# Two narrow attentions: values ahead of the output projection, VectorE's first maximum ahead of the low half of the output, stacked high halves sent ahead

## The chip, the cores and the metric

The kernel runs on one core of one Trainium2 chip. The metric is the device time of one execution in microseconds (us), here as the median of several runs. The engines are TensorE (PE in the profile; its weight loads are PEld), VectorE (DVE), ScalarE (ACT), GpSimd (POOL) and SyncE (SP), which here only issues DMAs. They run side by side, each through its own list in order, and wait for each other by semaphores.

## What is computed

Two layers on x (64 sequences of 128 tokens, width 128), each an attention over a context or over itself and then a mixture of experts. The change touches the first two attentions alone, which have 16 heads of width 8:

```python
x = x + _L0_xattn_ref(_layernorm(x, axis=-1), ctx_1024, ctx_1024, ...)
x = x + _L0_ffn_ref(_layernorm(x, axis=-1), ...)   # latent attention, then experts
x = x + _L1_xattn_ref(_layernorm(x, axis=-1), ctx_1024, ...)
x = x + _L1_ffn_ref(_layernorm(x, axis=-1), ...)

# in _L0_xattn_ref: 77 context rows as keys and values
logits = einsum('bhqd,bhkd->bhqk', query, key_) / sqrt(8)
attn = einsum('bhqk,bhkd->bhqd', softmax(logits), value)
return attn.transpose(0, 2, 1, 3).reshape(...) @ Wo + bo

# in _L0_ffn_ref: latent attention over the tokens themselves, causal
q = (x @ Wq.T); latent = layernorm(x @ Wdkv.T, ln_g, ln_b)
k = latent @ Wuk.T; v = latent @ Wuv.T
q = apply_rope(q); k = apply_rope(k)     # rotation by position
scores = where(causal, q k^T / sqrt(8), -inf); attn = softmax(scores) v
return attn @ Wo.T
```

## The kernel before, in words

One function, `narrow_attention`, builds both: with `latent=False` the attention over the context (tiles named a_, some 37 to 391 us of the span) and with `latent=True` the latent attention (tiles named m_, some 441 to 937 us). 64 sequences make 16 groups of four. A step is one sequence of a group (b = 0 to 3), so a stage has 64 steps. Every engine has its own list, written out by hand in a function `step`; that order is all the scheduling there is. Numbers are kept to more than 16 bits by splitting them into a high and a low half (names with h and l) and adding three products (`product`, L127 to L129).

Softmax needs the maximum of each row of scores before the exponentials. PE therefore makes the scores twice. `maxima` (L404 the mask, L409 the products) writes them with queries along the partitions, eight heads at a time, into one buffer, pM; DVE's `take_max` (L717, one for each half of the heads) reduces them. `negate` (L723) scales the maxima, PE's `max_transpose` (L416) turns them, `keep_max` (L729) copies them back. `scores` (L425 the mask, L430 the products, L438 the subtraction of the maxima) makes the scores turned, and ACT's `exps` (L568) takes the exponentials. `values` (L450, 16 products) multiplies them by the values of the step before; ACT's `keep_heads` (L574) copies the result, PE's `turn_heads` (L458) turns it, DVE's `divide` (L734, L738) divides by the sums. For the sequence before that one, `turn_output` (L463), ACT's `output_hi` (L580, L582), DVE's `output_lo` (L746, L748), PE's `project_output` (L127 to L129) and DVE's `residual` (L755) finish the output.

So in the step of sequence b the list of PE is: turn the maxima of b; a projection for the next group, if there is one in this slot; first maxima of b+1; turn the output of b-2; first half of the scores of b; project the output of b-2; values of b-1; second maxima of b+1; another projection; second half of the scores; turn the heads of b-1. DVE's list is: keep the maximum; its part of the projection; low half of the output; first maximum; residual; statistics and normalized rows for the group after next; second maximum; negation; its part of the second projection; the division.

The slots of the latent stage are, by step: q and qs (the rotated partner of q), k and ks, v and x, lat and latT. lat and latT make the latent rows of the group after next. DVE takes their mean and variance (`bn_stats` L697, `bn_aggr` L701), POOL the root (L831, L833, `latents`), and DVE normalizes (L704). The rotation: DVE multiplies by cosines and sines (L683), POOL adds (L862), ACT takes the high half (L550), POOL the low one (L866), all inside `rope` and `part`. The squares of the rows (ACT L561) go through a root of POOL (`squares`, L831 and L833) to DVE's `rms_rows` (L660), from which x of step 2 is turned (L366).

`stack`, on SP's queue, copies queries and keys of the next group into the stacked operands Qs and Ks, three rows r of each: high, high, low for the queries and high, low, high for the keys. That is 12 DMAs of 32 KB (L333) and 3 of larger size (L335). PE waits for all fifteen ahead of the first maxima of the next group's first sequence, which stand in step 3. In the kernel before, `stack` waits for the low half first and sends all rows after it.

Of the kernel before, what the change touches and what calls it, by code (L numbers as in the profile page):

```python
# [19 lines left out]
GB = 4  # L20
# [8 lines left out]
LAT = 64  # L29
# [151 lines left out]
def narrow_attention(nc, c, X, Y, latent):  # L181
# [14 lines left out]
    with ExitStack() as ctx:  # L196
# [124 lines left out]
        def stack(engine, g, p, what):  # L321

            if what == "q":
                engine.wait_ge(rope_lo, lin(g, 2, 1)) if latent else engine.wait_ge(evac, use(g, "q") + 1)
            else:
                engine.wait_ge(rope_lo, lin(g, 2, 2)) if latent else engine.wait_ge(evac, use(g, "k") + 1)
            settle(engine, c)
            wait(engine, s_ready, lin(g, 2 * GB, -2 * GB))
            settle(engine, c)
            for r in range(3):  # L330
                if what == "q":
                    for j in range(HQ):
                        engine.dma_start(Qs[32 * j + r:32 * j + 32:4, p, :, j % 2, :], (qh, qh, ql)[r][32 * j:32 * j + 32, :]).then_inc(sent, 16)  # L333
                else:
                    engine.dma_start(Ks[r:P:4, p, :, :GB * NK], (kh, kl, kh)[r][:, :GB * NK]).then_inc(sent, 16)  # L335
# [21 lines left out]
        def _(pe):  # L357
# [128 lines left out]
            def step(g, p, b, nxt, nxt2):  # L486
# [13 lines left out]
                scores(g, p, b, 0)  # L500
                if two:
                    project_output(*two)
                if before:
                    values(gp, pp, bp)
# [119 lines left out]
        def _(dve):  # L624
# [38 lines left out]
            def part(what, g, p):  # L663
# [30 lines left out]
                elif what == "lat":  # L694
                    dve.wait_ge(used, u + 1)
                    for b in range(GB):
                        dve.bn_stats(lstats[:, b, :], pP[:, b * LAT:(b + 1) * LAT]).then_inc(lat_st, 1)  # L697
                    for b in range(GB):
                        dve.wait_ge(lat_st, lin(g, GB, b + 1))
                        settle(dve, c)  # L700
                        dve.bn_aggr(laggr[:, b, :], lstats[:, b, :]).then_inc(lat_agg, 1)  # L701
                    dve.wait_ge(lat_rstd, lin(g, 1, 1))
                    for b in range(GB):
                        ts = dve.tensor_scalar(latn[:, b, :], pP[:, b * LAT:(b + 1) * LAT], laggr[:, b, 0:1],  # L704
                                               lrstd[:, b:b + 1], ALU.subtract, ALU.mult)
                    ts.then_inc(evac, 1)
                elif what == "latT":
                    dve.wait_ge(used, u + 1)
                    wait(dve, lat_lo, lin(g, 1, 0))
                    dve.tensor_scalar(lt, pP[:LAT, :TG], SM("lg", LAT), SM("lb", LAT), ALU.mult,  # L710
                                      ALU.add).then_inc(evac, 1)

# [45 lines left out]
            def begin():  # L758
# [4 lines left out]
                for what, k in start:  # L763
# [7 lines left out]
                    if what == "latT" and k:  # L771
                        take_max((None, 0), 0, 0)
                    part(what, (None, k), k)
# [7 lines left out]
            def step(g, p, b, nxt, nxt2):  # L781
# [7 lines left out]
                if what:  # L789
                    part(what, gw, (p + far) % 2)  # L790
                if two:
                    output_lo(*two)
                if more:
                    take_max(gn, bn, 0)
                if two:
                    residual(*two)
# [4 lines left out]
                if latent and b == 2 and nxt2:  # L801
                    rms_rows(shift(g, 2))
                if more:
# [21 lines left out]
        def _(pool):  # L825
# [31 lines left out]
            def rope(what, g):  # L857
                if what in ("qs", "ks"):
# [3 lines left out]
                    pool.tensor_tensor(t1[:, k, :], t1[:, k, :], t2[:, k, :], ALU.add).then_inc(rope_sum, 1)  # L862
                    pool.wait_ge(rope_sum, lin(g, 2, 1 + k))
# [22 lines left out]
            def step(g, p, b, nxt, nxt2):  # L886
                if b == 0 and nxt2:
                    rows(shift(g, 2))
                for half_ in (0, 1):
                    what, gw, far = slot(b, half_, g, nxt, nxt2)  # L890
                    if what:
                        rope(what, gw)
                if b == 1 and nxt2:
                    squares(shift(g, 2))
# [1960 lines left out]
```

## Time and profile before

| what | us |
|---|---|
| median of 3 runs | 1976.58 |
| lowest and highest run | 1973.33, 1977.42 |
| span of the profiled execution | 1970.2 |
| PE busy in it | 1504.9 (76%) |
| DVE busy | 1354.8 (69%) |
| ACT busy | 1174.0 (60%) |
| POOL busy | 791.4 (40%) |

The span runs from the first to the last instruction of the profiled execution; the time of a run also holds what lies around it. Busy shares are means over stages with different limits. To judge an order of work one reads a stage: the windows give the busy time of each engine in it, the waits say who stood for whom, and the timeline shows each engine's instructions in order of time. A timeline row gives the start and the duration in us, the engine, the line of the kernel, the operation, what it writes and reads, and how many instructions were merged; brackets hold the idle time of the engine before it and who ended that.

### The profile page before, as it was taken

The numbers are of one execution on the slowest core, as the hardware profiler recorded it, in microseconds if no ns is written. First come the engines' busy times: TensorE is split into PE (matmuls) and PEld (weight loads), VectorE is DVE, ScalarE is ACT, GpSimd is POOL, SyncE is SP. The second block draws the span as 40 slices with busy tenths as digits, with TensorE's granted clock in tenths as the row PEclk, the third lists the DMA queues.
The fourth block names the chain that finished last, engine by engine and source line by source line (L and its number), as shares of the span: only waits on it lengthen the run. The fifth ranks groups of instructions, "written<-read, shape, count | busy, mean of one in ns | idle before, by whom it ended". The sixth has DMA issues, their size and how long they took to land. (4 is left out here: it accounts for less than half of the span.)

```text
span 1970.2 us, 63623 instructions
## 1 busy us (share of the span) xinstructions
PE 1504.9 (76%) x22193; PEld 1114.2 (57%) x22194; DVE 1354.8 (69%) x3761; ACT 1174.0 (60%) x2992; POOL 791.4 (40%) x836
## 2 busy tenths in 40 slices
PE   3888888838878887878324995888888886699991
PEld 2666666515555555556223782666666665587780
DVE  4778777548777777776553664778788876566665
ACT  2666666615444544445423993987888784477770
POOL 1000000023232322221584562447766666776661
PEclk9999999959999999999556996999999897799995
DMA  2222121000010100010012221001111000233227
GB/s 81 61 59 66 57 60 48 25 17 31 21 34 19 34 20 33 19 33 18 27 42 74 77 67 48 23 23 45 45 33 36 30 31 31 79 92 103 74 75 258
DMA packets 119870, 100.93 MB, mean 51 GB/s; under 512 B 18355, under 2 KB 111030, under 8 KB 119632
## 3 DMA queue, kind: packets, MB, share of 16 engines
q1 hardware_dynamic: 97712, 67.62, 11.8%
q0 software_dynamic: 12928, 25.60, 3.7%
q10 hardware_dynamic: 8992, 4.47, 0.8%
q8 instruction: 159, 2.61, 0.5%
q14 instruction: 79, 0.65, 0.1%
HBM read 43.30 MB, written 32.96 MB: 39 GB/s over the span
## 5 line engine op out<-in xcount | busy, mean ns | idle before, releaser
L2623 POOL DMA_INDIRECT e_back<-e_out_rows,e_G x142 | 150.2, 1057 | 73.1 <-issue 51.1
L1584 ACT ACTIVATE w_weights<-w_pS,w_ng 128x77 f32<-128x77 f32 x512 | 157.9, 339 | 25.5 <-DVE w_ng L1682 25.3
L717 DVE TENSOR_REDUCE m_mx<-m_pM 128x8 f32<-128x1024 f32 x128 | 155.5, 1215 | 22.5 <-PE m_pM L409 22.2
L568 ACT ACTIVATE m_PT<-m_pS 128x1024 f32<-128x1024 f32 x128 | 130.4, 1019 | 59.4 <-PE m_pS L438 58.1
L1192 POOL DMA_INDIRECT e_rows<-re_R,re_index x128 | 128.9, 1007 | 63.5 <-issue 38.8
L568 ACT ACTIVATE a_PT<-a_pS 77x1024 f32<-77x1024 f32 x128 | 130.5, 1019 | 29.3 <-PE a_pS L438 25.3
L2644 DVE TENSOR_TENSOR e_gl<-e_g,e_gh 128x512 f16<-128x512 f32 x142 | 98.3, 692 | 58.6 <-ACT e_g L2599 54.6
L831 POOL TENSOR_SCALAR a_var<-a_aggr 128x4 f32<-128x4 f32 x16 | 3.1, 193 | 307.2 <-DVE a_aggr L643 307.2
L717 DVE TENSOR_REDUCE a_mx<-a_pM 128x8 f32<-128x616 f32 x128 | 101.3, 792 | 34.2 <-PE a_pM L409 34.2
L1804 POOL TENSOR_TENSOR w_weights<-w_weights,w_rec 128x616 f32<-128x616 f32 x64 | 77.9, 1217 | 107.1 <-DVE w_rec L1686 106.8
L1584 ACT ACTIVATION_READ_ACCUMULATOR w_weights<-w_pS,w_ng 128x1 f32 x512 | 113.5, 222 | 0.0
L2596 ACT ACTIVATE e_gh<-e_pU 128x512 f16<-128x512 f32 x142 | 84.8, 597 | 46.0 <-PE e_pU L129 45.9
L127 PE MATMUL e_pL<-YW,e_gh 128*128 x568 | 109.2, 221 | 2.2 <-DVE e_gl L2644 1.8
L128 PE MATMUL e_pL<-YW,e_gh 128*128 x568 | 103.8, 221 | 0.0
L129 PE MATMUL e_pL<-YW,e_gl 128*128 x568 | 102.9, 220 | 0.0
L2227 POOL DMA_INDIRECT e_back<-e_out_rows,e_G x70 | 71.9, 1027 | 63.2 <-DVE e_out_rows L2378 49.0
L2599 ACT ACTIVATE e_g<-e_pU 128x512 f32<-128x512 f32 x142 | 84.2, 593 | 0.0
L2366 DVE TENSOR_TENSOR e_gl<-e_g,e_gh 128x512 f16<-128x512 f32 x70 | 49.2, 703 | 48.0 <-ACT e_g L2162 45.2
L1464 PE MATMUL w_pW<-ident,w_weights 128*77 128x128 f32 x512 | 72.1, 287 | 12.2 <-POOL w_weights L1804 12.2
L127 PE MATMUL e_pU<-e_TH,YW 128*128 128x256 f16 x284 | 78.7, 277 | 1.4 <-DVE e_TL L2636 1.0
L128 PE MATMUL e_pU<-e_TL,YW 128*128 128x256 f16 x284 | 78.5, 276 | 0.0
L129 PE MATMUL e_pU<-e_TH,YW 128*128 128x256 f16 x284 | 78.5, 276 | 0.0
(401 smaller groups left out, 5688.8 us busy)
## 6 DMA issues: line engine op xcount, KB each, us to landing
e_G<-e_rows SPq DMA_DIRECT2D x106, 132.0 KB, 2.3
e_B<-e_back SPq DMA_DIRECT2D x16, 512.0 KB, 6.9
X<-in_x SPq DMA_DIRECT2D x16, 256.0 KB, 3.0
Qs<-a_qh SPq DMA_DIRECT2D x128, 32.0 KB
Qs<-m_qh SPq DMA_DIRECT2D x128, 32.0 KB
Ks<-m_kh SPq DMA_DIRECT2D x32, 128.0 KB
YW<-e_back SPq DMA_DIRECT2D x16, 256.0 KB, 3.2
w_stage<-in_late SPq DMA_DIRECT2D x16, 256.0 KB
```

The lines of the kernel that those rows point to most:

```text
L127: pe.matmul(out, lh, rh, start=first, stop=False, **kw)
L128: pe.matmul(out, lh, rl, start=False, stop=False, **kw)
L129: return pe.matmul(out, ll, rh, start=False, stop=last, **kw)
L568: act.activation(PT[:NK, b % 2, 8 * half:8 * half + 8, :], pS[:NK, :, :], ACT.Exp, scale=float(1.0 / np.sqrt(HD))).then_inc(exp_done, 1)
L717: dve.tensor_reduce(out=mx[:, 8 * half:8 * half + 8], in_=pM[:, :, :NK], op=ALU.max, axis=AX.X).then_inc(m_max, 1)
L1192: pool.indirect_dma_start(out=self.rows_dram, out_offset=bass.IndirectOffsetOnAxis(ap=self.index[:, q, b, r:r + 1], axis=0), in_=self.R[:, ...
L1584: ac = act.activation(weights[:, b % 2, n, :], pS[:, n // HB, n % HB, :KC], ACT.Exp, bias=ng[:, b % 2, n:n + 1], scale=float(WD) ** -0.5, ...
L1804: pool.tensor_tensor(weights[:, b % 2], weights[:, b % 2], rec[:, b % 2].rearrange("p (h o) -> p h o", o=1).to_broadcast([P, WH_, KC]), AL ...
L2596: act.activation(gh[:, u], pU[:, u], ACT.Gelu).then_inc(hi, 1)
L2599: act.activation(g32[:, half], pU[:, u], ACT.Gelu).then_inc(full, 1)
L2623: pool.indirect_dma_start(out=back, out_offset=bass.IndirectOffsetOnAxis(ap=G[:, r, s, D:D + 1].bitcast(I32), axis=0), in_=out_rows[:, r, ...
L2644: dve.tensor_tensor(gl[:, u], g32[:, half], gh[:, u], ALU.subtract).then_inc(lo, 1)
```

## The change

Five places of `narrow_attention` are changed; all operations stay, and no buffer is added.

- SP: `stack` waits for the scores that free its buffer and for the high half, sends the rows that hold high halves, waits for the low half, and sends the rest.
- PE: `values` of the sequence before stands ahead of `project_output`.
- DVE: the first `take_max` stands ahead of `output_lo`, and `residual` behind the statistics and rows of the group after next.
- DVE, slot lat: the statistics (`latent_stats`) are a function of their own, in the old place; the normalization that needs POOL's root comes after the first maximum and the low half of the output.
- POOL: `squares` stands inside `rope` of ks, between the addition and the low half.

```diff
--- before.py
+++ after.py
@@ -320,14 +320,18 @@
 
         def stack(engine, g, p, what):
 
-            if what == "q":
-                engine.wait_ge(rope_lo, lin(g, 2, 1)) if latent else engine.wait_ge(evac, use(g, "q") + 1)
-            else:
-                engine.wait_ge(rope_lo, lin(g, 2, 2)) if latent else engine.wait_ge(evac, use(g, "k") + 1)
-            settle(engine, c)
             wait(engine, s_ready, lin(g, 2 * GB, -2 * GB))
             settle(engine, c)
-            for r in range(3):
+            engine.wait_ge(hi_made, hi_count(g, what + "s" if latent else what))
+            settle(engine, c)
+            lows = {"q": 2, "k": 1}
+            for r in (0, 3 - lows[what], lows[what]):
+                if r == lows[what]:
+                    if what == "q":
+                        engine.wait_ge(rope_lo, lin(g, 2, 1)) if latent else engine.wait_ge(evac, use(g, "q") + 1)
+                    else:
+                        engine.wait_ge(rope_lo, lin(g, 2, 2)) if latent else engine.wait_ge(evac, use(g, "k") + 1)
+                    settle(engine, c)
                 if what == "q":
                     for j in range(HQ):
                         engine.dma_start(Qs[32 * j + r:32 * j + 32:4, p, :, j % 2, :], (qh, qh, ql)[r][32 * j:32 * j + 32, :]).then_inc(sent, 16)
@@ -498,10 +502,10 @@
                 if two:
                     turn_output(*two)
                 scores(g, p, b, 0)
+                if before:
+                    values(gp, pp, bp)
                 if two:
                     project_output(*two)
-                if before:
-                    values(gp, pp, bp)
                 if more:
                     maxima(pn, bn, 1, gn)
                 what, gw, far = slot(b, 1, g, nxt, nxt2)
@@ -692,13 +696,6 @@
                                              pP[:NK, b * P:(b + 1) * P].rearrange("k (h d) -> k h d", h=H))
                     cp.then_inc(evac, 1)
                 elif what == "lat":
-                    dve.wait_ge(used, u + 1)
-                    for b in range(GB):
-                        dve.bn_stats(lstats[:, b, :], pP[:, b * LAT:(b + 1) * LAT]).then_inc(lat_st, 1)
-                    for b in range(GB):
-                        dve.wait_ge(lat_st, lin(g, GB, b + 1))
-                        settle(dve, c)
-                        dve.bn_aggr(laggr[:, b, :], lstats[:, b, :]).then_inc(lat_agg, 1)
                     dve.wait_ge(lat_rstd, lin(g, 1, 1))
                     for b in range(GB):
                         ts = dve.tensor_scalar(latn[:, b, :], pP[:, b * LAT:(b + 1) * LAT], laggr[:, b, 0:1],
@@ -709,6 +706,15 @@
                     wait(dve, lat_lo, lin(g, 1, 0))
                     dve.tensor_scalar(lt, pP[:LAT, :TG], SM("lg", LAT), SM("lb", LAT), ALU.mult,
                                       ALU.add).then_inc(evac, 1)
+
+            def latent_stats(g):
+                dve.wait_ge(used, use(g, "lat") + 1)
+                for b in range(GB):
+                    dve.bn_stats(lstats[:, b, :], pP[:, b * LAT:(b + 1) * LAT]).then_inc(lat_st, 1)
+                for b in range(GB):
+                    dve.wait_ge(lat_st, lin(g, GB, b + 1))
+                    settle(dve, c)
+                    dve.bn_aggr(laggr[:, b, :], lstats[:, b, :]).then_inc(lat_agg, 1)
 
             def take_max(g, b, half):
                 dve.wait_ge(m_ready, lin(g, 2 * GB, 2 * b + half + 1))
@@ -770,6 +776,8 @@
                         rms_rows((None, k))
                     if what == "latT" and k:
                         take_max((None, 0), 0, 0)
+                    if what == "lat":
+                        latent_stats((None, k))
                     part(what, (None, k), k)
                     if what == "latT" and k == 0:
                         norm_rows((None, 1))
@@ -786,20 +794,24 @@
                 two = earlier(g, b, 2)
                 keep_max(g, b)
                 what, gw, far = slot(b, 0, g, nxt, nxt2)
-                if what:
+                if what == "lat":
+                    latent_stats(gw)
+                elif what:
                     part(what, gw, (p + far) % 2)
-                if two:
-                    output_lo(*two)
                 if more:
                     take_max(gn, bn, 0)
                 if two:
-                    residual(*two)
+                    output_lo(*two)
+                if what == "lat":
+                    part(what, gw, (p + far) % 2)
                 if b == 0 and nxt2:
                     norm_stats(shift(g, 2))
                 if b == 1 and nxt2:
                     norm_rows(shift(g, 2))
                 if latent and b == 2 and nxt2:
                     rms_rows(shift(g, 2))
+                if two:
+                    residual(*two)
                 if more:
                     take_max(gn, bn, 1)
                     negate(gn, bn)
@@ -854,12 +866,14 @@
                 root(g, lambda: pool.wait_ge(lat_agg, lin(g, GB, GB)), own_count(g, "lat"), laggr[:, :, 1], lrstd[:],
                      1.0, LN_EPS, lvar[:], lat_rstd)
 
-            def rope(what, g):
+            def rope(what, g, between=None):
                 if what in ("qs", "ks"):
                     k = 0 if what == "qs" else 1
                     hi, lo = (qh, ql) if what == "qs" else (kh, kl)
                     pool.wait_ge(evac, use(g, what) + 1)
                     pool.tensor_tensor(t1[:, k, :], t1[:, k, :], t2[:, k, :], ALU.add).then_inc(rope_sum, 1)
+                    if between:
+                        squares(between)
                     pool.wait_ge(rope_sum, lin(g, 2, 1 + k))
                     pool.wait_ge(hi_made, hi_count(g, what))
                     stacked(pool, g)
@@ -889,9 +903,7 @@
                 for half_ in (0, 1):
                     what, gw, far = slot(b, half_, g, nxt, nxt2)
                     if what:
-                        rope(what, gw)
-                if b == 1 and nxt2:
-                    squares(shift(g, 2))
+                        rope(what, gw, shift(g, 2) if what == "ks" and nxt2 else None)
 
             pool.wait_ge(zeroed, 3)
             if latent:
```

## Rows read from the trace of the kernel before

**Rows 1.** Windows: length, busy us of PE, PEld, DVE, ACT, POOL; clock; DMA.

```profile
46.00:390.00 344.00, 300.71 (x5507) 209.75 (x5504) 264.19 (x787) 224.01 (x323) 15.60 (x26) 1.00 0.18 54
...
445.00:930.00 485.00, 397.63 (x6677) 277.96 (x6675) 366.01 (x1034) 234.28 (x419) 139.41 (x158) 0.96 0.08 27
```

**Rows 2.** Waits, 480 to 920 us: total us, times, longest.

```profile
PE m_pO L127 <- DVE m_ol L746: 28.0, 40, 2.0
...
DVE m_xn L704 <- POOL m_lrstd L833: 19.8, 13, 1.5
...
PE m_pM L404 <- DMA Ks<-m_kh: 14.5, 14, 3.3
```

**Rows 3.** Timeline (start us, us, engine, line): products of two groups, 13 groups apart.

```profile
464.13 0.40 PE L404 MATMUL m_pM<-maskM,pickM 64*128 64x256 bf16 x4 [1.05 <-DMA Ks<-m_kh]
...
878.68 0.39 PE L404 MATMUL m_pM<-maskM,pickM 64*128 64x256 bf16 x4 [1.15 <-DMA Ks<-m_kh]
```

**Rows 4.** Timeline, 833 to 847 us: stacking of one group, latent stage.

```profile
833.51 0.63 ACT L550 ACTIVATE m_qh<-m_t 128x512 f16<-128x512 f32 x1 [0.88 <-POOL m_t L862]
...
834.30 1.16 POOL L866 TENSOR_TENSOR m_ql<-m_t,m_qh 128x512 f16<-128x512 f32 x1 [0.83 <-ACT m_qh L550]
...
835.63 5.77 SPq L333 DMA_DIRECT2D Qs<-m_qh  x8
```

**Rows 5.** Timeline, 847 to 855 us: step 3 of a group, latent stage.

```profile
847.84 0.39 PE L404 MATMUL m_pM<-maskM,pickM 64*128 64x256 bf16 x4 [0.44 <-DMA Ks<-m_kh]
...
849.95 1.10 DVE L704 TENSOR_SCALAR m_xn<-m_pP,m_laggr,m_lrstd 128x64 f32<-128x64 f32 x4 [1.52 <-POOL m_lrstd L833]
...
851.16 1.21 DVE L717 TENSOR_REDUCE m_mx<-m_pM 128x8 f32<-128x1024 f32 x1
...
851.39 0.22 PE L127 MATMUL m_pO<-SH,m_oh 128*128 128x128 f16 x1 [1.91 <-DVE m_ol L746]
...
851.65 1.06 PE L450 MATMUL m_pV<-m_PT,V 128*9 128x128 f32 x32
...
852.64 0.39 PE L404 MATMUL m_pM<-maskM,pickM 64*128 64x256 bf16 x4
...
853.30 1.23 DVE L717 TENSOR_REDUCE m_mx<-m_pM 128x8 f32<-128x1024 f32 x1 [0.73 <-PE m_pM L409]
...
855.01 0.22 PE L416 MATMUL m_pT<-ident,ng 128*128 128x128 f16 x1
```

**Rows 6.** Timeline, 857 to 865 us: step 0 of the next group.

```profile
857.57 0.29 DVE L746 TENSOR_TENSOR m_ol<-m_pO,m_oh 128x128 f16<-128x128 f32 x1 [0.34 <-ACT m_oh L580]
...
863.64 0.63 ACT L550 ACTIVATE m_qh<-m_t 128x512 f16<-128x512 f32 x1 [1.19 <-POOL m_t L862]
```

**Rows 7.** Windows, 655 to 662 us: a pause of PE and what followed.

```profile
655.00:658.60 3.60, 1.80 (x51) 1.33 (x47) 2.63 (x7) 1.06 (x2) 0.69 (x1) 1.00 0.00 0
658.70:662.00 3.30, 3.30 (x34) 2.21 (x29) 2.20 (x3) 0.89 (x2) 0.00 (x0) 0.50 0.00 0
```

**Rows 8.** Timeline, 644 to 651 us: step 2 of a group, latent stage.

```profile
646.85 1.16 POOL L866 TENSOR_TENSOR m_kl<-m_t,m_kh 128x512 f16<-128x512 f32 x1 [0.80 <-ACT m_kh L550]
...
649.42 0.87 DVE L660 TENSOR_SCALAR m_xn<-YW,m_rr 128x128 f32 x4 [0.89 <-POOL m_rr L833]
...
650.35 0.66 PE L366 MATMUL m_pP<-ident,m_xn 128*128 128x128 f32 x4 [1.13 <-DVE m_xn L660]
```

**Rows 9.** Line 652 over 445 to 930 us, least, median, most ns.

```profile
L652 DVE TENSOR_SCALAR YW<-X,m_aggr,m_rstd x56: 331/338/799, 451.0 to 866.8; - x40, 128x128 f32<-128x128 f32 x16
```

**Rows 10.** Timeline, 450 to 453 us: VectorE and POOL.

```profile
450.56 1.16 POOL L866 TENSOR_TENSOR m_ql<-m_t,m_qh 128x512 f16<-128x512 f32 x1 [0.86 <-POOL m_t L862]
451.00 1.57 DVE L652 TENSOR_SCALAR YW<-X,m_aggr,m_rstd 128x128 f32<-128x128 f32 x4
```

**Rows 11.** Timeline, 210 to 213 us: step 3 of a group, first stage.

```profile
210.42 0.23 PE L127 MATMUL a_pO<-SH,a_oh 128*128 128x128 f16 x1
...
212.16 0.80 DVE L717 TENSOR_REDUCE a_mx<-a_pM 128x8 f32<-128x616 f32 x1 [0.84 <-PE a_pM L409]
```

## The prediction

> **What bounds the kernel now.** I read the stages first [rows 1]. Only the two narrow attentions are touched: the first (names in a_) runs its 64 steps in about 344 us, TensorE (PE) busy 300.7 us of it and its granted clock 1.00 throughout; the latent one (names in m_) takes 485 us with PE busy 397.6 us and the clock at 0.96. So the first stage has little idle time to give back, and the latent stage has more. Then the waits of the latent stage [rows 2] and, as the reader should, the timeline of one group of four steps. One instant stands out there: the first-maximum products of the next group, L404 in step 3, which I call M. They wait for the stacked keys (a DMA) in 14 of 14 groups [rows 2]. From M of one group to M of the next the stage runs on a ring of two legs. Over 13 groups it takes 878.68 - 464.13 = 414.55 us, 31.89 us a group [rows 3].
>
> Leg one, from M to the high half of the rotated queries (qh, ScalarE L550): M at 847.84, qh ready at 863.64 + 0.63 = 864.27, so 16.43 us [rows 5, 6]. Leg two, from qh to the next M: qh ready at 833.51 + 0.63 = 834.14, then POOL makes the low half until 834.30 + 1.16 = 835.46, the first of fifteen sends starts at 835.63, and M follows at 847.84: 13.70 us, of which 12.21 us are the sends, one behind the other on SP's queue, and the last landing [rows 4, 5]. These two undisturbed legs make 30.13 us; the mean of 31.89 is 1.76 us above. Most of that is the clock: behind a pause the granted clock stands at 0.50 for the next 3.3 us, PE busy throughout [rows 7], and 0.96 as a mean over 485 us [rows 1] is some 39 us at the lower level (1.2 GHz instead of 2.4), 2.6 us in each of 15 groups, costing up to half of that where PE is the bound. The rest, an estimate of 0.3 us, I leave to irregular sends.
>
> **The change part by part.**
>
> **Leg two: high halves sent ahead.** Eight of the twelve query sends and two of the three key sends read only high halves; they no longer wait for the low ones. The first send then follows qh, not ql, by the 0.17 us that it now follows ql (835.63 - 835.46). That is 13.70 - 0.17 - 12.21 = 1.32 us less. SP gets one more wait and semaphore step in front of each of three batches; no row prices it. Bounds: 0, and 0.5 us (three times 0.17, that same distance). I take 0.25. Queued behind these waits on SP are only later sends of the same group. The first waits now stand in front of qh: the scores of the group before, finished a whole step earlier, cost nothing. Leg two becomes 0.17 + 12.21 + 0.25 = 12.63 us, a saving of 1.07.
>
> **POOL's squares moved** ahead of the low half of the keys. Before, POOL makes kl (646.85, 1.16 us), then the root of the squares; VectorE (DVE) stands 0.89 us for it before L660 and PE 1.13 us for the rows that this yields [rows 8]. Moved, the root runs while ScalarE makes kh. kl comes about 1.3 us later, still ahead of its key send, the last of fifteen. In steps 1 and 2 PE also loses its wait for the low half of the output (28.0 us over 40 times, 0.7 each [rows 2]; I count 0.25 a step here). So PE arrives at M 1.13 + 0.5 = 1.6 us earlier in leg two. It arrived 0.44 us before the keys [rows 5], 13.26 us after qh, and now arrives 11.6 after it. The keys land at 12.63: the DMA queue stays the bound, by 1.0 us, and this part of the change saves nothing by itself. It only allows the saving of 1.07.
>
> **A rule weighed against that.** On one occasion L652, a DVE operation from SBUF to SBUF, ran into POOL's low half: POOL from 450.56 to 451.72, DVE's four operations 1.57 us instead of about 1.10, the longest single one 799 ns against a median of 338 [rows 9, 10]; it ended as POOL did. The new order sets up such meetings twice a group: the normalized rows of step 1 move up beside ql, those of step 2 beside kl. The Trainium skill, SBUF — State Buffer, section "SBUF: two separate sides", says that VectorE's two-port operations and GpSimd's hold one shared port pair exclusively, so that the later one waits for the whole of the other; by that rule, and this trace agrees with 799 ns against 338, the move of the squares costs time on DVE. From the rows alone: the meetings cost between 0 (no overlap) and 1.16 us each. I take 0.8 in sum, less than the 1.0 us of cover that the sends leave.
>
> **Leg one, step 3: statistics of the latents split, first maximum up, values up.** Relative to M at full clock [rows 5]: PE pauses from 1.64 (3.55 - 1.91) until the output projection at 3.55; values start at 3.81 and take 0.99, second-maximum products at 4.80, VectorE's second maximum at 5.46, the transpose that opens the next step (L416) at 7.17. The pause stands because DVE waits 1.52 us for POOL's root (L704), works 1.02 us on it, makes the low half of the output, and only then PE may project. After the change DVE does its first maximum while POOL roots: the statistics that POOL needs are over by M or soon after, so it starts 0.66 after M (the distance of L404 to L717 in the second half, 853.30 - 852.64), takes 1.21, ends at 1.87, and the low half (0.29, L746 of rows 6) is done at 2.16. PE starts values at 1.64 and ends them at 2.63, projects until 2.89 (0.26 as before, 851.65 - 851.39), second products at 2.89. DVE meanwhile does L704, 1.10 us, until 3.26 and the residual (estimate 0.3) until 3.56; the second maximum starts at max(2.89 + 0.66, 3.56) = 3.56. From there to L416 it stays 855.01 - 853.30 = 1.71: 5.27 instead of 7.17. That is 1.90 us.
>
> **Leg one, step 0.** The first maximum no longer stands behind the low half, which waited 0.34 us for ScalarE [rows 6], and the residual falls in behind the statistics, where the projection is over: I take 0.4, with bounds 0 and 0.5. L550 then comes 2.3 us sooner, and leg one is 14.1 us.
>
> **The clock.** PE's pause of 1.91 us goes and nothing over about 1 us is left. With busier PE I expect 1.00 here, as in the first stage, whose PE stays as busy [rows 1]. If the pauses at M are enough for a fall, that 1.46 us a group stays.
>
> **Ends.** The first and the last group outside the 13 save 1.1 and 3.3 us; the two opening stackings, one a stage, start their sends earlier too, some 1 us each: 6.4 us together. Beginning and end of a stage are otherwise as before.
>
> **The first stage.** Here values ahead of the projection swap two blocks of PE's list whose sum stays; both lie ahead of the second-maximum products. Step 3: the projection starts at 210.42 and DVE's second maximum at 212.16, after 0.84 us of idle time [rows 11]. Moved 0.99 later, the projection starts at 211.41; the second products keep their place. The residual now comes after the projection, at about 212.0, and ends near 212.3: up to 0.13 us late. In 32 steps of this kind that is 4 us lost; in the others the low half's wait is hidden, 0.1 us each, 3 us gained. I take 0, bounds -4 and +5.
>
> **The sum.** A group takes 14.1 + 12.63 + 0.3 = 27.05 us instead of 31.89: 4.84 times 13 is 62.9 us. With 6.4 us for the ends it is 69 us. The profiled execution's span is 1970.2 us; around it lie 6.4 us up to the median of 1976.58 (runs from 1973.33 to 1977.42). 1976.6 - 69 = 1907.
>
> **The rivals.**
> - The clock still falls, now behind the waits at M: 1.46 x 15 = 22 us back, 1929 us. For it: a 0.50 stretch follows a pause now [rows 7]. Against it: the first stage holds 1.00 with short pauses.
> - The early sends don't start early, because one of the waits in front of them comes late, or SP's queue is held by the low halves: 1.2 us x 15 back, 1925 us. This is the change not doing what it says. Against it: the scores that it waits for are a step old by then.
> - The port meetings cost 1.16 each and overrun the cover: 2.3 - 1.0 = 1.3 us a group, 19 us, 1926. For it: rows 9 and 10. Against it: one meeting shifts the next away.
> - Slower: the residual, behind a projection that is a block of values (0.99 us) later, holds DVE's second maximum back by all of it in all 128 steps. That is 127 us, less the 69: 2034 us. It decides from the point where the second maximum could start before the residual; today it starts 1.74 us after the projection begins [rows 11], and the residual needs only some 0.6 + 0.3. Where the second products still come behind the values, as here, the price is 0.13 at most.
> - The gain of leg one is taken back entirely by a wait that I don't see at M: 1976, no change.
>
> **How the numbers follow.** The forecast, 1907, gets 0.66; the clock 0.12; late sends 0.08; the ports 0.08; slower 0.04; no change 0.02. The unknown costs of the forecast (SP's waits, step 0, the first stage, shorter leg one by the 0.5 us that DVE may gain, over 15 groups) reach from 1888 to 1917. To hold eight in ten the range takes in the next cases: 1888 to 1930. A measurement of this kernel tells 0.2%, about 4 us, from no change; faster 0.94, within 0.2% 0.02, slower 0.04.
>
> **What would show it.** Right: in the latent stage M follows M by about 27 us; the first query send starts some 0.2 us behind qh; PE has no pause near 1.9 us in step 3, and L704 no wait for POOL; the clock is at 1.00. The waits at M for Ks stay, at about 1 us each. In the first stage the 64 steps take the same 344 us within 5. Wrong: M waits for nothing (then PE or the ports bound leg two), L660 longer than 0.87 us behind kl, or a clock as now.

## The result, and the profile after

The kernel after takes 1908.71 us (median of 4 runs, 1903.74 to 1912.91) beside 1977.0 of the kernel before on the same chip: 0.9655, with a 95% interval from 0.9625 to 0.9684. The forecast was 1907. Its profiled execution, 1903.74 us, has a span of 1901.7, which is 68.5 less than before. The sum is right; where the time comes from is only partly so, and that is the subject of what follows.

Stages first. The timeline of the kernel after at the first row of the first attention, of the latent attention, and of the latent attention's last group (L420, the maxima turned), and at the first M that the periods below count from (L408):

```profile
36.54 0.29 PE L420 MATMUL a_pT<-ident,ng 128*128 128x128 f16 x1 [1.11 <-DVE ng L729]
...
427.28 0.29 PE L420 MATMUL m_pT<-ident,ng 128*128 128x128 f16 x1 [1.84 <-DVE ng L729]
...
449.26 0.40 PE L408 MATMUL m_pM<-maskM,pickM 64*128 64x256 bf16 x4 [1.21 <-DMA Ks<-m_kl]
...
845.69 0.23 PE L420 MATMUL m_pT<-ident,ng 128*128 128x128 f16 x1 [0.29 <-DVE ng L729]
```

The same of the kernel before (its first M stands in [rows 3]):

```profile
37.27 0.29 PE L416 MATMUL a_pT<-ident,ng 128*128 128x128 f16 x1 [1.11 <-DVE ng L723]
...
441.21 0.29 PE L416 MATMUL m_pT<-ident,ng 128*128 128x128 f16 x1 [1.84 <-DVE ng L723]
...
914.50 0.23 PE L416 MATMUL m_pT<-ident,ng 128*128 128x128 f16 x1 [0.29 <-DVE ng L723]
```

Taken apart, the first stage went from 403.94 to 390.74 (13.2 us less, where I had put 0) and the latent one from 473.29 to 418.41 (54.9 less, where I had put 69). Two misses of opposite sign. I use these two differences, called a and m, for every kernel below.

Now the latent stage. The windows (columns as in [rows 1]) of the two stages and of two short stretches behind pauses, kernel after:

```profile
46.00:390.00 344.00, 299.92 (x5514) 211.23 (x5510) 260.85 (x813) 225.62 (x333) 17.93 (x30) 0.98 0.18 54
445.00:860.00 415.00, 371.62 (x6450) 263.22 (x6452) 358.50 (x999) 224.18 (x400) 131.91 (x150) 0.98 0.09 30
505.10:508.40 3.30, 3.30 (x48) 2.02 (x47) 1.77 (x8) 1.62 (x2) 0.00 (x0) 0.50 0.00 0
724.60:730.00 5.40, 5.40 (x70) 3.35 (x72) 2.69 (x7) 1.90 (x3) 0.00 (x0) 0.50 0.00 0
```

And its waits from 480 to 840 us, the two that matter:

```profile
PE m_pM L408 <- DMA Ks<-m_kl: 17.1, 13, 3.4
...
PE m_pT L420 <- issue: 5.5, 2, 2.9
```

The projection's wait for the low half and DVE's for POOL's root, 28.0 and 19.8 us in [rows 2], are gone from the first places of that list. PE now waits for the last stacked keys at M in every group of this stretch; [rows 2] had 14.5 us of it. The new line is the second one: PE waited for nothing that the profile shows, twice, ahead of L420. And the clock of the latent stage is 0.98, not 1.00: 20.5 us at half clock in four falls, where the kernel before had 41.0 us in ten. (The 0.98 of the first stage's window is no fall within it: the window now reaches past its last step into a stretch at half clock that begins at 375.3 us.)

One group of the kernel after, timeline:

```profile
785.58 0.39 PE L408 MATMUL m_pM<-maskM,pickM 64*128 64x256 bf16 x4 [0.87 <-DMA Ks<-m_kl]
...
786.24 1.22 DVE L723 TENSOR_REDUCE m_mx<-m_pM 128x8 f32<-128x1024 f32 x1 [0.50 <-PE m_pM L413]
...
787.15 1.06 PE L454 MATMUL m_pV<-m_PT,V 128*9 128x128 f32 x32
...
787.38 0.28 DVE L752 TENSOR_TENSOR m_ol<-m_pO,m_oh 128x128 f16<-128x128 f32 x1
787.58 1.09 DVE L701 TENSOR_SCALAR m_xn<-m_pP,m_laggr,m_lrstd 128x64 f32<-128x64 f32 x4
788.14 0.23 PE L127 MATMUL m_pO<-SH,m_oh 128*128 128x128 f16 x1
...
788.42 0.39 PE L408 MATMUL m_pM<-maskM,pickM 64*128 64x256 bf16 x4
...
790.78 0.22 PE L420 MATMUL m_pT<-ident,ng 128*128 128x128 f16 x1
...
799.07 0.63 ACT L554 ACTIVATE m_qh<-m_t 128x512 f16<-128x512 f32 x1 [0.90 <-POOL m_t L874]
799.79 5.77 SPq L337 DMA_DIRECT2D Qs<-m_qh  x8
...
806.73 1.16 POOL L880 TENSOR_TENSOR m_kl<-m_t,m_kh 128x512 f16<-128x512 f32 x1
807.10 1.46 DVE L664 TENSOR_SCALAR m_xn<-YW,m_rr 128x128 f32 x4
...
812.08 0.39 PE L408 MATMUL m_pM<-maskM,pickM 64*128 64x256 bf16 x4 [0.64 <-DMA Ks<-m_kl]
```

An undisturbed group, M to M: 812.08 - 785.58 = 26.50 us. M to L420 takes 5.20, M to qh 799.70 - 785.58 = 14.12, and the first send starts 0.09 behind qh. Compare [rows 5]: the projection follows the values without a pause, and L701 (L704 before) waits for nothing. POOL's kl and DVE's L664 meet: 1.46 us for four operations that took 0.87 in [rows 8].

### The profile page after: what moved, and what is told of

It reads as the page before. It is cut to its first block and busy times, and to the rows that moved or that the text cites. A ratio compares the mean times of both kernels' runs of the same rounds, so it can differ in the third digit from the quotient of the medians.

```text
span 1901.7 us, 63719 instructions
## 1 busy us (share of the span) xinstructions
PE 1488.7 (78%) x22193; PEld 1108.6 (58%) x22194; DVE 1353.1 (71%) x3761; ACT 1173.8 (62%) x2992; POOL 791.4 (42%) x836
## 5 line engine op out<-in xcount | busy, mean ns | idle before, releaser
L723 DVE TENSOR_REDUCE m_mx<-m_pM 128x8 f32<-128x1024 f32 x128 | 155.7, 1217 | 21.6 <-PE m_pM L413 21.2
```

What stands on the lines that cost most here:

```text
L723: dve.tensor_reduce(out=mx[:, 8 * half:8 * half + 8], in_=pM[:, :, :NK], op=ALU.max, axis=AX.X).then_inc(m_max, 1)
```

## The experiments

The table has the measured medians, the ratio to the kernel before (95% interval), the two stages, the median from M to M over 13 groups, PE's median pause at M, and the time at half clock in the falls that begin within m. The stages are from the profiled execution. The ratio is to runs of the kernel before made beside each kernel, so where two kernels are close it says more than the difference of two medians.

| kernel | us | ratio | a | m | M to M | pause at M | half clock |
|---|---|---|---|---|---|---|---|
| before | 1977.0 | | 403.9 | 473.3 | 31.20 | 0.61 | 41.0 |
| after | 1908.7 | 0.9655 [0.9625, 0.9684] | 390.7 | 418.4 | 26.92 | 0.90 | 20.5 |
| e1 sends only | 1974.0 | 0.9999 [0.9981, 1.0017] | 403.6 | 471.4 | 31.49 | 0.00 | 41.0 |
| e2 no sends | 1948.3 | 0.9879 [0.9836, 0.9922] | 390.4 | 456.6 | 29.91 | 2.66 | 51.2 |
| e3 squares back | 1894.2 | 0.9597 [0.9559, 0.9635] | 390.1 | 411.0 | 27.19 | 0.00 | 6.8 |
| e4 values back | 2026.0 | 1.0269 [1.0227, 1.0311] | 478.8 | 445.0 | 29.19 | 0.02 | 13.7 |
| e5 latents together | 1931.6 | 0.9754 [0.9708, 0.9799] | 391.1 | 448.0 | 29.20 | 0.91 | 34.1 |
| e6 residual early | 1945.5 | 0.9843 [0.9787, 0.9899] | 415.7 | 427.9 | 28.12 | 0.01 | 10.2 |
| e7 eleven sends | 1885.0 | 0.9519 [0.9476, 0.9562] | 390.0 | 407.8 | 26.10 | 0.00 | 17.1 |
| e8 keys on two queues | 1891.2 | 0.9562 [0.9519, 0.9606] | 390.4 | 405.3 | 26.64 | 0.00 | 10.2 |
| e9 after again | 1909.3 | 0.9665 [0.9628, 0.9702] | 390.5 | 422.7 | 26.89 | 1.00 | 20.5 |
| e10 no loops | 1885.9 | 0.9545 [0.9510, 0.9581] | 382.4 | 406.9 | 26.57 | 0.91 | 10.2 |
| e11 no loops, squares back | 1889.3 | 0.9557 [0.9530, 0.9584] | 382.7 | 412.9 | 27.18 | 0.00 | 6.8 |
| e12 no loops, two queues | 1869.6 | 0.9446 [0.9430, 0.9463] | 382.7 | 396.5 | 26.34 | 0.00 | 3.4 |

### Which part brings it

**e1: the early sends alone**, in the kernel before.

```diff
 def stack(engine, g, p, what):
-    engine.wait_ge(rope_lo, ...)
+    engine.wait_ge(hi_made, hi_count(g, what + "s" if latent else what))
...
-    for r in range(3):
+    for r in (0, 3 - lows[what], lows[what]):
+        if r == lows[what]:
+            engine.wait_ge(rope_lo, ...)
```

> The kernel before with the sends alone changed: high halves sent ahead, every other list as before. If the ring of two legs holds and PE is the next bound of leg two, the sends can give back only what PE stood at M for the keys, 1.04 us in the mean of the kernel before and 0.44 in a clean group: some 0.7 x 15 = 10 us, 1967 us, M to M about 31 us. If the queue alone sets leg two, it shrinks by the whole 1.25 us: 1.25 x 15 = 19 us, 1958 us. If the ring is set by the orders of PE and DVE alone, nothing changes: 1977 us. The first stage stays at 5.2 to 6.4 us a step in each case.

Nothing: 0.9999. The waits of e1, 480 to 920 us:

```profile
PE m_pO L127 <- DVE m_ol L750: 38.7, 40, 2.4
...
PE m_pM L408 <- DMA Ks<-m_kl: 1.6, 1, 1.6
```

The keys come early enough, and PE's pause only moves from M to the projection: 28.0 us over 40 times becomes 38.7, while 14.5 us at M become 1.6 [rows 2]. I read this as a ring bound by both, where shortening one of them passes the time to the other.

**e2: all but the sends**: the kernel after with the old `stack`.

```diff
-    engine.wait_ge(hi_made, hi_count(g, what + "s" if latent else what))
+    engine.wait_ge(rope_lo, ...)
...
-    for r in (0, 3 - lows[what], lows[what]):
+    for r in range(3):
```

> The changed kernel with the sends alone as before: all fifteen behind the low half. If the queue is what M waits for, M comes later by all of 1.3 us a group, 15 x 1.3 = 20 us, and the two openings 2 us: 1930 us; PE's pause at M grows from 0.9 to some 2.2 us, and if that is enough for the clock to fall, up to 15 x 1.5 = 22 us more, 1953 us. If leg two is bound by PE and not by the queue, 1909 to 1912 us. The gain of the first stage (13 us) stays in each case.

1948.3 us. Its wait at M, 480 to 880 us:

```profile
PE m_pM L404 <- DMA Ks<-m_kh: 39.1, 14, 4.0
```

PE stands 2.7 us in each group, and behind such pauses the clock falls in nearly every group: 51.2 us at half clock. So e1 gives nothing, e2 gives 26 us of the 1974.7 measured beside it (0.8% to 1.6%), and both together 68: the parts need each other. The first stage has its 13 us here too (390.4), so these owe nothing to the sends.

**e3: POOL's squares in the old place.**

```diff
-    rope(what, gw, shift(g, 2) if what == "ks" and nxt2 else None)
+    rope(what, gw)
+if b == 1 and nxt2:
+    squares(shift(g, 2))
```

> The changed kernel with POOL's squares back behind the low half of the keys. If they only give cover, L664 starts about 1 us later in step 2, PE reaches M some 0.5 us later (DVE no longer meets the low half on the port), and PE's pause there, 0.9 us, takes it: 0 to 4 us, 1909 to 1913. If it lies on the path, PE's 1.13 us a group come back: 15 x 1.13 = 17 us, 1926 us.

A miss: 1894.2, some 14 us faster than the kernel after by the medians and 12 by the ratios. The step that was to be tested came out as expected, though. Timeline of e3, step 2:

```profile
609.87 0.87 DVE L664 TENSOR_SCALAR m_xn<-YW,m_rr 128x128 f32 x4 [1.57 <-POOL m_rr L845]
...
610.80 0.66 PE L370 MATMUL m_pP<-ident,m_xn 128*128 128x128 f32 x4 [1.47 <-DVE m_xn L664]
```

PE waits 1.47 us for the rows, and then not at M; the period's median is 27.19 against 26.92. The 14 us had to come from elsewhere, and the mean of the kernel after (27.91) beside its median says where to look: at single long groups. That is the next section but one.

**e4: values behind the projection again**, all else as after.

```diff
 scores(g, p, b, 0)
-if before:
-    values(gp, pp, bp)
 if two:
     project_output(*two)
+if before:
+    values(gp, pp, bp)
```

> The changed kernel with PE's order alone as before: the projection ahead of the values, DVE's first maximum still ahead of the low half. If values are the cover under which the low half may come late, PE now stands for the low half and then does the values, and the second products come 0.6 to 1.0 us later: in the first stage some 0.6 x 64 = 38 us, in the latent one some 1.2 us a group in leg one and 0.5 in leg two, 25 us: about 1972 us. If the gain comes from DVE's order and the values' place is indifferent, 1909 us.

2026.0 us, slower than the kernel before, and mostly in the first stage (478.8). Timeline of e4, first stage:

```profile
62.31 0.22 PE L127 MATMUL a_pO<-SH,a_oh 128*128 128x128 f16 x1 [1.29 <-DVE a_ol L754]
```

Its window of that stage:

```profile
46.00:390.00 344.00, 286.16 (x4462) 201.29 (x4454) 220.64 (x662) 182.72 (x266) 14.39 (x24) 0.83 0.16 48
```

With DVE's first maximum ahead of the low half, the projection has to wait for both. The values are the work that covers this; without them PE stands 1.29 us in this step, and the clock falls 23 times in the first stage, to a mean of 0.83 where [rows 1] has 1.00. The expectation had the wait and not the clock.

**e5: the latents' statistics and rows in one piece ahead of the first maximum**, as before.

```diff
-if what == "lat":
-    latent_stats(gw)
-elif what:
+if what == "lat":
+    latent_stats(gw)
+if what:
     part(what, gw, (p + far) % 2)
```

> The changed kernel with the normalization of the latents right behind their statistics, as before; all else changed. If DVE's stand for POOL's root is what held step 3, the first maximum comes after 1.52 us of standing and 1.02 of work, and the second maximum about 1.85 us later: 15 x 1.85 = 28 us, 1937 us, PE pauses some 2 us in step 3, and with a clock that falls behind such pauses up to 20 us more, 1957 us. If the sends or another wait cover it, 1909 to 1915 us. The first stage is the same as in the changed kernel.

1931.6 us: by the medians, some 23 us of the 68 are the split's. Waits of e5, 480 to 880 us:

```profile
DVE m_xn L701 <- POOL m_lrstd L843: 18.2, 12, 1.5
...
PE m_pO L127 <- DVE m_ol L752: 16.7, 11, 1.8
```

Both lines of [rows 2] are back, each once a group.

**e6: the residual directly behind the low half**, ahead of the statistics.

```diff
 if what == "lat":
     part(what, gw, (p + far) % 2)
+if two:
+    residual(*two)
 if b == 0 and nxt2:
     norm_stats(shift(g, 2))
```

> The changed kernel with the residual right behind the low half, ahead of the statistics and rows. If DVE then stands for PE's projection, 0.6 to 0.8 us in steps 0 and 1 of each group: first stage 32 x 0.7 = 22 us, latent stage 0.7 us in leg one and 0.6 in leg two, 15 x 1.3 = 20 us: about 1950 us. If its place is indifferent, 1909 us.

1945.5 us, 25 us of it lost in the first stage. Its waits, 100 to 380 us:

```profile
DVE X L761 <- PE a_pO L478: 41.2, 49, 2.1
```

The kernel after has 27.9 us in 31 times there. It is the rival "slower" in small: a projection that comes a block of values later holds up the residual, if nothing is between.

### The pause at M

**e7: eleven sends instead of fifteen.** The queries' row r = 1, the second copy of their high half, is not sent, so the scores lack one of their three products.

```diff
-SENT = 3 * HQ + 3
+SENT = 2 * HQ + 3
...
-for r in (0, 3 - lows[what], lows[what]):
+for r in (0, 2) if what == "q" else (0, 2, 1):
```

> The changed kernel with four of the twelve query sends of each group left out (the second copy of the high half isn't written, so the scores miss one of their three products): eleven sends for fifteen, in both stages. If M waits for the queue, leg two loses up to four sends of 0.71 us, but PE arrives only 0.6 to 0.9 us before the keys now: 15 x 0.8 = 12 us, 1897 us, with no pause at M, and if the pauses behind late keys no longer throw the clock, up to 10 us more, 1887 us. The first stage has cover there and stays. If the queue isn't the bound, 1909 us.

1885.0 us, just below what was expected. M waits for nothing, and M to M is 26.10 instead of 26.92: the sends bound leg two, and without four of them PE's own work bounds it 0.9 us earlier (a median of 11.7 us against 12.6), of which leg one takes 0.3 back (14.4 against 14.2).

**e8: two of the keys' sends on ScalarE's queue**, nothing left out.

```diff
+if latent and b == 2 and nxt:
+    stack(act, shift(g, 1), 1 - p, "k", (0, 2))
...
-stack(sp, shift(g, 1), 1 - p, "k")
+stack(sp, shift(g, 1), 1 - p, "k", (1,) if latent else None)
```

> The changed kernel with two of the three key sends of the latent stage issued by ScalarE, behind its copy of the heads in step 2, and one by SP. Nothing is left out. If M waits for SP's queue, the last send starts about 1.3 us earlier and M waits for PE: 0.6 to 0.9 us a group, 10 to 13 us, 1897 us. If issuing costs ScalarE as much as SP (0.6 us each) and its high half of x comes late by it, 1905 to 1915 us.

1891.2 us. Timeline of e8 ahead of an M:

```profile
660.00 2.81 SPq L337 DMA_DIRECT2D Qs<-m_ql  x4
...
661.97 1.19 ACTq L339 DMA_DIRECT2D Ks<-m_kh  x2
...
663.22 0.58 SPq L339 DMA_DIRECT2D Ks<-m_kl  x1
...
665.69 0.39 PE L408 MATMUL m_pM<-maskM,pickM 64*128 64x256 bf16 x4
```

The keys' two sends go out beside the queries' last ones. M has no wait in brackets here, its median pause is zero, and the stage is 13 us shorter than after. This is most of what e7 shows to be there, at no loss of work.

### Where e3's 14 us came from

In the kernel after, three periods from M to M, those that end at 724.50, 753.9 and 785.58 us, take 32.0, 29.4 and 31.7 us; the others some 27. Timeline of the kernel after, at two places:

```profile
700.74 0.23 PE L420 MATMUL m_pT<-ident,ng 128*128 128x128 f16 x1 [2.87 <-issue]
...
724.50 0.61 PE L408 MATMUL m_pM<-maskM,pickM 64*128 64x256 bf16 x4 [3.43 <-DMA Ks<-m_kl]
```

The first opens a group at which the loop over groups jumps back (the fifth to the fourteenth group run as a loop of two groups a round, so there are four jumps in a stage). The page's rows on the queue that brings instructions (packets, MB, share), kernel after and then kernel before:

```profile
q8 instruction: 141, 2.31, 0.5%
```

```profile
q8 instruction: 159, 2.61, 0.5%
```

A packet is 16 KB. The kernel before has a pause of 2.3 to 2.6 us at all four jumps of its latent stage, the kernel after at two of four (2.87 and 2.59), e3 at none, with 123 packets: 9 packets more with each, spread over the round of two groups behind the jump. The theory for e3 was then: it has no advantage of its own, it only happened not to fetch its loop again. The rival: the squares' new place costs 14 us, by the meetings at the port.

The late landing of the keys ahead of 724.50 belongs to the same round. The kernel after's DMA queues (packets, MB, share) from about the end of the last key send to M, here (721.2 to 724.5 us) and at the undisturbed M of 812.08 us (810.5 to 812.1 us):

```profile
q1 hardware_dynamic: 280, 0.25, 24.0%
q8 instruction: 1, 0.02, 2.7%
```

```profile
q1 hardware_dynamic: 288, 0.26, 48.6%
```

M came 3.28 us behind the end of the last send in the first case and 1.52 in the second. In the 14 traces M waits for the keys 121 times. In 21 of them the keys take over 2 us (2.2 to 4.0), and in each of the 21 an instruction packet starts between 0.2 us before and 0.9 us after the end of the last send; of the other hundred (1.5 to 1.9 us) one has such a packet, of 8 KB. That is a coincidence in the traces, and no run moves such a packet by itself.

**e9: the kernel after, unchanged, once more.**

> The changed kernel once more, unchanged. In its first profile PE stood 2.9 and 2.6 us ahead of L420 at two of the four jumps back of the loop over groups, and packets of the instruction queue flowed again behind those two jumps alone; with the squares back there were none of either. If that differs from one execution to the next, another number of such pauses is seen here; if it belongs to the kernel, again two, at the jumps into groups 10 and 12. Time as before, 1904 to 1913 us; M to M 26.5 to 27.1 us where there is no pause.

1909.3 us; in its profiled execution three jumps of four have a pause (3.23, 3.92 and 2.69 us), with 150 packets. So the number differs between executions of one and the same kernel. The profiled executions differ in it throughout: four such jumps in before, e1, e2, e4 and e5, three in e7, two in e8, one in e6. The latent stages of after and e9 stand 11.5 and 15.8 us above that of e10, which follows; over two and three jumps this is an estimate of 5 to 6 us each. A difference of some 10 us between two kernels with loops, such as part of e2's or e5's, need not come from their edit; that e5's edit counts is seen in its undisturbed periods, 28.0 to 28.8 us against 26.5 to 27.1 after.

**e10 and e11: no loops**, in the kernel after and in e3.

```diff
+def each_group(engine, body):
+    for c in range(NG):
+        body((None, c), c % 2, c + 1 < NG, c + 2 < NG)
...
-groups(engine, lambda g, p, nxt, nxt2: [step(g, p, b, nxt, nxt2) for b in range(GB)])
+each_group(engine, lambda g, p, nxt, nxt2: [step(g, p, b, nxt, nxt2) for b in range(GB)])
```

> The changed kernel with both loops over groups written out, so that no engine jumps back in the two narrow attentions; the work is the same. If the pauses ahead of L420 come from fetching instructions again behind a jump, they go, and with them the falls of the clock behind them: M to M about 26.8 us in all groups, 15 us off the latent stage, and the groups 4 to 13 of the first stage take the 20.8 us of groups 1 to 3 instead of 21.6: 8 us. About 1886 us. If code that runs once must be fetched at the same price everywhere, pauses appear elsewhere and the time is 1905 us or more.

> The same without loops, and POOL's squares back behind the low half of the keys. If the 14 us that the squares' old place gained was the fetching of instructions, it is gone here: M to M stays at 27.2 us against 26.8 and the time is 0 to 6 us above the kernel without loops, about 1890 us. If the squares' new place itself costs 14 us (through the pauses at M and the clock), this kernel is again some 14 us faster, about 1872 us.

1885.9 (1881.82 to 1892.07) and 1889.3 (1887.94 to 1890.02): the 14 us are gone, and the two orders cannot be told apart by the time of the runs. No pause ahead of the maxima's turning is left in either. In the first stage the ten looped groups get 0.8 us shorter each as well (21.6 to 20.8 us; 390.5 to 382.4 for the stage), though no jump there shows a pause as long; where these 8 us came from stays open. For the latent stage the theory holds. Why e3 with loops never fetched again, in any of its groups, stays open: its lists differ from those of after in POOL's alone.

**e12: e8 without loops.**

> Both at once: the loops over groups written out, and two of the three key sends of the latent stage issued by ScalarE. Without loops M to M stood at 26.6 us with 0.9 us of pause at M; if that pause is SP's queue, it goes, M to M is about 26.0 us, and 0.6 to 1.0 us for each of 15 groups come off 1886: 1871 to 1877 us. If the two queues only share the same transfers, 1886 us as without them.

1869.6 us, 0.9446 [0.9430, 0.9463]: the fastest here, and 39 us below the kernel after. Its windows:

```profile
445.00:830.00 385.00, 356.69 (x6315) 254.52 (x6315) 349.44 (x974) 220.42 (x395) 130.69 (x148) 1.00 0.10 31
```

With no jump there is no pause ahead of L420, M waits for over 1 us in four groups only (1.1 to 1.9 us), the clock falls once, and PE is busy 93% of the stretch.

## Why the prediction was right, and where it was not

**The two legs.** Right to 0.1 us: leg one has a median of 14.15 us (14.1 in the sum), leg two 12.6 (12.63). Step 3 from M to the turning took 5.20 (5.27). The first send came 0.1 behind qh (0.17).

**The pause at M** stayed, 0.9 us (1.0 in the sum): e7 and e8 show that it is the queue, as the prediction had it. That the squares' move "saves nothing by itself" was too low: the sum had PE arrive at M 0.13 us behind the keys without it (13.26 - 0.5 against 12.63), and the period is 0.6 us longer without it (27.18 in e11, 26.57 in e10; the profiled stage 412.9 against 406.9), though the runs' times do not separate the two.

**The ports.** The meeting is there (L664 1.46 against 0.87, and L656 1.17 against some 1.10 of L652 before) and costs 0.66 in sum where I took 0.8. The pause at M covers it.

**The clock: half wrong.** I expected 1.00 and the rival 15 falls, 22 us. Four came. One came behind a pause of 1.85 us at M, one within the pause of 3.43, one at a jump's 2.59, one behind the last M's 2.87; the usual 0.9 at M was followed by none. The step that failed is "nothing over about 1 us is left": true of the undisturbed group, which I had taken for all. Jumps remain, and late landings, which in the traces go with fetched instructions.

**The term of the sum that was too large.** Thirteen periods gave 414.55 - 362.82 = 51.7 us (M of the kernel after at 449.26 and 812.08 us), not 62.9: 27.91 us a group as a mean, not 27.05. The clean group is as predicted; the difference sits in the two rounds behind a jump whose code was fetched again (32.0, 29.4 and 31.7 us against 27), by the pause, the late landing and the half clock behind both. Of the pauses in [rows 2] and [rows 7] I had looked at those with a named releaser. The kernel before had this row, four times:

```profile
757.99 0.28 PE L416 MATMUL m_pT<-ident,ng 128*128 128x128 f16 x1 [2.32 <-issue]
```

It was in no term. The "0.3 us for irregular sends" was the place where it belonged. The ends brought 54.9 - 51.7 = 3.2 us instead of 6.4.

**The term that was too small: the first stage**, 13.2 us against 0 (bounds -4 and +5). DVE's list is what bounds step 0 below, and I had read rows of step 3 alone. Timeline of the kernel before, step 0, DVE:

```profile
214.97 0.23 DVE L729 COPY a_mT<-a_pT 128x128 f16<-128x128 f16 x1
...
216.03 0.79 DVE L717 TENSOR_REDUCE a_mx<-a_pM 128x8 f32<-128x616 f32 x1
216.87 0.29 DVE L755 TENSOR_TENSOR X<-a_pO,X 128x128 f32 x1
217.21 0.87 DVE L636 BATCH_NORM_STATS2 a_stats<-X 128x6 f32 x4
...
218.50 0.80 DVE L717 TENSOR_REDUCE a_mx<-a_pM 128x8 f32<-128x616 f32 x1
```

The same of the kernel after:

```profile
207.77 0.23 DVE L735 COPY a_mT<-a_pT 128x128 f16<-128x128 f16 x1
...
208.58 0.79 DVE L723 TENSOR_REDUCE a_mx<-a_pM 128x8 f32<-128x616 f32 x1
209.29 0.34 DVE L754 SCALAR_TENSOR_TENSOR a_ol<-a_pO,small,a_oh 128x128 f16<-128x128 f32 x1
209.54 0.86 DVE L640 BATCH_NORM_STATS2 a_stats<-X 128x6 f32 x4
...
210.76 0.29 DVE L761 TENSOR_TENSOR X<-a_pO,X 128x128 f32 x1
210.97 0.79 DVE L723 TENSOR_REDUCE a_mx<-a_pM 128x8 f32<-128x616 f32 x1
```

From the copy of the turned maxima to the second maximum DVE runs its list with hardly a gap in both, so what it saves here shortens the step: 218.50 - 214.97 = 3.53 us before, 210.97 - 207.77 = 3.20 after. Of the 0.33 us, 0.13 lie between the first maximum and what follows it (0.84, now 0.71): before, that was the residual, and the projection's last matmul had only ended at 216.70. The sum has no term for this. Another 0.13 lie behind the residual (0.34, now 0.21). One of the looped groups, step by step: 6.35, 5.96, 5.42 and 4.84 us before, 5.96, 5.70, 5.16 and 4.84 after. Step 3 gains nothing, where I had up to 0.13 lost; the others 0.39, 0.26 and 0.26, where I had counted 0.1 for a low half's wait: 0.9 us a group, 14 in sixteen. That the values' and the residual's places are both needed is shown by e4 and e6; that these distances are the whole of the 13 us is read from rows and has no run of its own.

**The other rivals.** The sends did start early. The rival "slower" decides from the residual's place, as e6 shows at a fifth of its price (25 us of 127); the change moves the residual too, and so keeps clear of it. The low bound of 1888 held 5 us for the first stage, where 13 came.

So 1907 against 1908.7 is two errors of 14 and 13 us that cancel, and that it came within 2 us is luck. The mechanism of the latent stage was right, a term was missing in it, and the first stage had a gain that I had excluded.

## What to carry to other kernels

A stage bound by a ring pays in full only when every arc of it is shortened: early sends alone gave 0, the new order alone 26 us (13 of them in the first stage, outside the ring), both 68. Price a move in each kind of step that it touches, not in the one that looks worst. Compare the mean with the median of a period before calling a clean period the stage: the difference is a cause of its own (here jumps of a loop whose code is fetched again), and it may be worth as much as the change.

## What the runs showed of the hardware

In these kernels a jump back of a loop can stand PE for 1.5 to 4.0 us ("issue" in brackets), with nine 16 KB packets on the instruction queue in the round behind it; in one program it came at two jumps of four in one execution and at three in another. Without loops it is gone, and the kernel took 23 us of 1909 less, 8 of them in the first stage, whose jumps show no such pause. The Trainium skill, Runtime: NRT & Kernel Launch, section "Instruction fetch mechanics", says that an engine's instruction memory is refilled in 16 KiB blocks and that a taken branch whose target is no longer held has to wait for a fetch; these traces agree for some of the jumps, and add the price.

The packets of that queue meet other transfers: in the 21 of 121 waits in which the keys landed over 2 us behind the end of the last send, an instruction packet had started within 0.9 us of it, and the usual 1.5 to 1.6 us became up to 4.0.

PE's pauses and its clock: in the first stage of e4, pauses of 0.6 to 1.6 us ahead of 54 of 62 projections went with 23 falls to 0.50, while of the fourteen pauses of 1.47 to 1.62 us ahead of L370 in e3, one in each 27 us, thirteen were followed by none. In these rows a single pause's length does not tell whether the clock falls.
